# Attention with the values held in TensorE and the probabilities streamed, and the layer norm's scaling on ScalarE

### Which function is being tuned?

```python
def _layernorm(x, axis=-1, eps=1e-05):
    m = jnp.mean(x, axis=axis, keepdims=True)
    v = jnp.var(x, axis=axis, keepdims=True)
    return (x - m) / jnp.sqrt(v + eps)
...
        q = split_heads(query @ Wq + bq)
        k = split_heads(key @ Wk + bk)
        v = split_heads(value @ Wv + bv)
        scores = jnp.einsum('bhqd,bhkd->bhqk', q, k) / np.sqrt(HEAD_DIM)
        ...
        weights = jax.nn.softmax(scores, axis=-1)
        out = jnp.einsum('bhqk,bhkd->bhqd', weights, v)
        out = out.transpose(0, 2, 1, 3).reshape(B, -1, D_MODEL)
        return out @ Wo + bo
...
        h = jnp.einsum('becd,efd->becf', x, w1) + b1[None, :, None, :]
        h = jax.nn.gelu(h, approximate=False)
        y = jnp.einsum('becf,edf->becd', h, w2) + b2[None, :, None, :]
...
    x = x + jnp.tanh(g_xattn[0]) * _L0_xattn_ref(_layernorm(x, axis=-1), ctx_1024, ...)
    x = x + jnp.tanh(g_ffn[0]) * _L0_ffn_ref(_layernorm(x, axis=-1), ...)
```

### Which lines change?

The product of values and probabilities swaps its operands: 32 value columns of a pair are stationary and 128 tokens of probabilities stream. Four pairs write to four groups of 32 output partitions of the same columns, so the output is transposed already. A second set of products, with a stationary matrix of counted keys, writes each denominator to all 16 rows of its head. The reciprocal is taken of the 128 by 256 block of replicated denominators. The transposes of the attention output are gone; its high part is read from SBUF once all four tiles are normalised. The scaling of both layer norms moves from VectorE to ScalarE, with a small VectorE operation for minus mean times rstd.

```diff
             def weighted_values(g, t):
...
-                for j in range(PAIRS):
-                    last = mm(attn_ps[t % 2][:, j * PW:j * PW + PVN], probT[:, t % 2, j, :], vals[:, t, j * PW:j * PW + PVN],
-                              start=True, stop=True)
+                bank = attn_ps[t % 2]
+                for c in range(C):
+                    for weights, at in ((None, 0), (counted[:, :], D)):
+                        for j in range(QUADS):
+                            pair = c * QUADS + j
+                            lhs = vals[:, t, pair, :] if weights is None else weights
+                            last = mm(bank[j * PW:(j + 1) * PW, at + c * P:at + (c + 1) * P], lhs, probT[:, t % 2, pair, :],
+                                      start=True, stop=True)
                 last.then_inc(pv_ready, 1)
-
-            def o_transposed(g):
-
-                transposes(trans_ps, attn, o_ready, g * B, oT_ps_ready)
...
-                ffn_out(e, 2, 0, 2)
-                o_transposed(g)
-                ffn_out(e, 2, 2, 5)
+                ffn_out(e, 2, 0, 5)
...
             def o_hi(g):
-                for c in range(C):
-                    act.wait_ge(oT_ps_ready, g * C + c + 1)
-                    activation(oT_hi[:, c, :], trans_ps[c][:, :], ACT.Copy).then_inc(oT_hi_ready, 1)
+                act.wait_ge(o_ready, g * B + B)
+                for c in range(C):
+                    activation(oT_hi[:, c, :], oT[:, c, :], ACT.Copy).then_inc(oT_hi_ready, 1)
+
+            def scaled(g, n):
+
+                xg = group(g)
+                for t in range(B):
+                    if t % 2 == 0:
+                        act.wait_ge((mean1_ready, mean2_ready)[n], g * 2 + t // 2 + 1)
+                    activation(norm[:, t, :], xg[:, t, :], ACT.Identity, scale=rstd[:, n, t:t + 1],
+                               bias=neg_mean[:, n, t:t + 1]).then_inc((xn_ready, x1n_ready)[n], 1)
...
                 prob_out(g, 3)
+                if more:
+                    scaled(g + 1, 0)
                 o_hi(g)
                 if more:
                     x_hi(g + 1)
+                scaled(g, 1)
+                if more:
                     q_hi(g + 1)
                 f_hi(g)
...
             def normalise(g, t):
                 if t >= 2:
                     dve.wait_ge(o_ready, g * B + t - 1)
+                if t == 0:
+                    dve.wait_ge(oT_ready, g * C)
                 dve.wait_ge(pv_ready, g * B + t + 1)
-                pairs = attn_ps[t % 2][:, 0:PAIRS * PW].rearrange("p (j n) -> p j n", n=PW)
-                v.reciprocal(rden[:, t % 2, :].rearrange("p (j a) -> p j a", a=2), pairs[:, :, 2 * HD:PW]).then_inc(rden_done, 1)
+                v.reciprocal(rden[:, t % 2, :], attn_ps[t % 2][:, D:2 * D]).then_inc(rden_done, 1)
                 dve.wait_ge(rden_done, g * B + t + 1)
...
+                v.tensor_tensor(oT[:, :, t * P:(t + 1) * P], attn_ps[t % 2][:, 0:D].rearrange("p (c t) -> p c t", c=C),
+                                rden[:, t % 2, :].rearrange("p (c t) -> p c t", c=C), ALU.mult).then_inc(o_ready, 1)
```

More of the change, by code:

```diff
@@ L47 @@
 PAIRS = H // 2
-PW = 2 * HD + 2
-PVN = 96
+PW = 2 * HD
+QUADS = 4
 EPS = 1e-5
@@ L91, in build @@
         keys_lo = sb("keys_lo", [P, B, C, HG, K], F32R)
-        vals = sb("vals", [P, B, (PAIRS - 1) * PW + PVN])
+        vals = sb("vals", [P, B, PAIRS, PW])
+        counted = sb("counted", [P, PW])
+        rden = sb("rden", [P, 2, D])
         ident = sb("ident", [P, P])
@@ L110, in build @@
         smax = sb("smax", [P, 2, H])
-        rden = sb("rden", [P, 2, H])
+        neg_mean = sb("neg_mean", [P, 2, B])
         mcol_i = sb("mcol_i", [P, 1], I32)
@@ L123, in build @@
         kT = hid[:, 1, :].rearrange("p (c b k) -> p c b k", c=C, b=B)
+        oT = attn[:, :, :].rearrange("p b d -> p (b d)").rearrange("p (c t) -> p c t", c=C)
         bv_sb = attn[:, 0, :]
@@ L131, in build @@
         mrow_i = sb("mrow_i", [K, K], I32)
-        tri = sb("tri", [K, K])
-        ones = sb("ones", [P, P])
-        ident2 = sb("ident2", [K, 2, K])
+        tri = rden[0:K, 1, P:P + K]
+        ones = rden[:, 0, 0:P]
+        ident2 = rden[0:K, 1, 0:P].rearrange("p (a k) -> p a k", a=2)
         score_ps = [stack.enter_context(nc.psum_tensor(f"score_ps{i}", [P, TOK], F32)) for i in range(2)]
@@ L155, in build @@
         gate_ready, bo_ready, wq_ready, wo_ready = sem("gate_ready"), sem("bo_ready"), sem("wq_ready"), sem("wo_ready")
+        mean1_ready, mean2_ready = sem("mean1_ready"), sem("mean2_ready")
         ln1_var, rstd1_ready, xn_ready, xb_ready = sem("ln1_var"), sem("rstd1_ready"), sem("xn_ready"), sem("xb_ready")
@@ L160, in build @@
         pT_ps_ready, pT_ready, pv_ready, o_ready = sem("pT_ps_ready"), sem("pT_ready"), sem("pv_ready"), sem("o_ready")
-        oT_ps_ready, oT_hi_ready, oT_ready = sem("oT_ps_ready"), sem("oT_hi_ready"), sem("oT_ready")
+        oT_hi_ready, oT_ready = sem("oT_hi_ready"), sem("oT_ready")
         wo_ps_ready, x1_ready, ln2_var, rstd2_ready, x1n_ready, x1b_ready = sem("wo_ps_ready"), sem("x1_ready"), sem("ln2_var"), sem("rstd2_ready"), sem("x1n_ready"), sem("x1b_ready")
@@ L256, in _ @@
                              pattern=[[-1, P]], channel_multiplier=1).then_inc(pool_const, 1)
-            done(gp.memset(ident2[:, :, :], 0.0))
-            gp.affine_select(out=ident2[:, :, :], in_=ident2[:, :, :], compare_op=ALU.not_equal, fill=1.0, base=0,
+            done(gp.memset(ident2, 0.0))
+            gp.affine_select(out=ident2, in_=ident2, compare_op=ALU.not_equal, fill=1.0, base=0,
                              pattern=[[0, 2], [-1, K]], channel_multiplier=1).then_inc(pool_const, 1)
-            done(gp.memset(tri[:, :], 1.0))
-            gp.affine_select(out=tri[:, :], in_=tri[:, :], compare_op=ALU.is_ge, fill=0.0, base=0,
+            done(gp.memset(tri, 1.0))
+            gp.affine_select(out=tri, in_=tri, compare_op=ALU.is_ge, fill=0.0, base=0,
                              pattern=[[1, K]], channel_multiplier=-1).then_inc(pool_const, 1)
-            gp.memset(ones[:, :], 1.0).then_inc(pool_const, 1)
+            gp.memset(ones, 1.0).then_inc(pool_const, 1)
             done(gp.memset(head_of[:, :], 1.0))
@@ L271, in _ @@
             gp.memset(minus_half[:, :], -0.5).then_inc(pool_const, 1)
-            gp.memset(vals[:, :, :], 0.0).then_inc(vals_zero, 1)
+            gp.memset(vals[:, :, :, :], 0.0)
+            gp.memset(counted[:, :], 0.0).then_inc(vals_zero, 1)
             gp.memset(bv_w, 0.0).then_inc(vals_zero, 1)
@@ L344, in values_bias @@
                 for b in (half * 2, half * 2 + 1):
-                    dst = vals[:, b, 0:PAIRS * PW].rearrange("p (j n) -> p j n", n=PW)[:, :, 0:2 * HD]
-                    last = gp.tensor_tensor(dst, dst, bias, ALU.add)
+                    last = gp.tensor_tensor(vals[:, b, :, :], vals[:, b, :, :], bias, ALU.add)
                 last.then_inc(vals_ready, 1)
@@ L412, in _ @@
             pe.wait_ge(mask_ready, 1)
-            mm(attn_ps[0][0:K, 0:1], tri[:, :], mcol[0:K, :], start=True, stop=True)
-            mm(attn_ps[1][:, 0:1], ones[:, :], mcol[:, :], start=True, stop=True).then_inc(count_ps_ready, 1)
+            mm(attn_ps[0][0:K, 0:1], tri, mcol[0:K, :], start=True, stop=True)
+            mm(attn_ps[1][:, 0:1], ones, mcol[:, :], start=True, stop=True).then_inc(count_ps_ready, 1)
             pe.wait_ge(ctx_loaded, 16)
@@ L426, in context_transposed @@
                         last = mm(trans_ps[c][:, b * P:(b + 1) * P], ctx_sb[:, b, c * P:(c + 1) * P],
-                                  ident2[:, :, :].rearrange("p a k -> p (a k)"), start=True, stop=True)
+                                  rden[0:K, 1, 0:P], start=True, stop=True)
                 last.then_inc(ctx_ps_ready, 1)
@@ L457, in transposes, with first_free @@
                             last.then_inc(signal, 1)
+            def first_free(g):
+                return not (isinstance(g, int) and g == 0)
             def x_transposed(g):
+                if first_free(g):
+                    pe.wait_ge(o_ready, (g - 1) * B + B)
                 transposes(attn_ps, norm, xn_ready, g * B, xT_ps_ready)
@@ L593, in _ @@
             weighted_values(0, 3)
-            o_transposed(0)
             x_transposed(1)
@@ L675, in values_out @@
                     rows = slice(side * K, (side + 1) * K)
-                    dst = vals[rows, 2 * half:2 * half + 2, 0:PAIRS * PW].rearrange("p b (j n) -> p b j n", n=PW)
+                    dst = vals[rows, 2 * half:2 * half + 2, :, :]
                     src = attn_ps[half][rows, :].rearrange("p (b j n) -> p b j n", b=2, n=2 * HD)
@@ L729, in h_hi @@
                 activation(hT_hi[:, f, :], hid[:, f % 2, :], ACT.Copy).then_inc(h_hi_ready, 1)
+            scaled(0, 0)
             act.wait_ge(kT_ready, 1)
@@ L753, in _ @@
             prob_out(0, 3)
+            scaled(1, 0)
             o_hi(0)
             x_hi(1)
+            scaled(0, 1)
             q_hi(1)
```

(32 more changed lines are left out.)

### Where does the old version spend its time?

The page is one execution under the profiler, slowest core; times in us unless marked ns, Lnnn a source line. Parts: engine busy times, 40 slices in busy tenths (PEclk is TensorE's granted clock), DMA queues, the critical chain, the costliest instruction groups (busy, mean ns, idle before and its releaser), DMA issues.

```text
span 409.2 us, 7979 instructions
## 1 busy us (share of the span) xinstructions
PE 390.9 (96%) x2716; PEld 355.6 (87%) x2716; DVE 314.4 (77%) x632; ACT 228.6 (56%) x342; POOL 221.7 (54%) x273
## 2 busy tenths in 40 slices
PE   4989879999999999999999999999999999998997
PEld 4778758999889988999889988999889998898887
DVE  3999878597887789687986789687896789745461
ACT  1587266833876357833777346843767346841560
POOL 4679286055940869045950859035950859430740
PEclk9999979999999999999999999999999999999899
DMA  5940202102130021302130021302120021330101
GB/s 172 332 183 13 92 1 66 50 2 104 51 115 0 6 96 51 115 0 103 51 115 0 0 103 51 115 0 103 51 103 13 0 103 51 117 104 1 51 2 51
DMA packets 7742, 28.02 MB, mean 68 GB/s; under 512 B 1648, under 2 KB 3056, under 8 KB 5680
## 3 DMA queue, kind: packets, MB, share of 16 engines
q1 hardware_dynamic: 7728, 27.84, 18.9%
HBM read 23.65 MB, written 4.19 MB: 68 GB/s over the span
## 4 chain that ended last, share of the span: by engine, by line
issue 44%; POOL 26%; PE 19%; DVE 6%; POOLq 1%; DMA 1%; ACT 1%; SPq 1%; DVEq 0%
POOL w_lo L302 13%; POOL xs L290 4%; PE hid_ps L400 3%; PE hid_ps L405 3%; PE hid_ps L408 3%; PE attn_ps L507 3%; POOL rstd L281 3%; POOL xs L326 3%; POOL w_hi L298 3%; PE trans_ps L498 2%; PE score_ps L408 1%; DVE norm L841 1%; DMA xs<-in_x 1%; PE score_ps L400 1%; PE score_ps L405 1%
## 5 line engine op out<-in xcount | busy, mean ns | idle before, releaser
L281 POOL TENSOR_TENSOR rstd<-var_eps,minus_half 128x2 f32<-128x2 f32 x32 | 23.3, 745 | 154.3 <-DVE var_eps L832 154.2
L302 POOL TENSOR_TENSOR w_lo<-w_raw,w_hi 128x512 fp32r<-128x512 f32 x64 | 88.4, 1410 | 0.0
L906 DVE TENSOR_TENSOR hT_lo<-hid,hT_hi 128x512 fp32r<-128x512 f32 x64 | 61.1, 977 | 15.5 <-ACT hT_hi L729 15.3
L400 PE MATMUL hid_ps<-w_hi,hT_hi 128*128 128x256 f32 x240 | 71.3, 297 | 0.0
L408 PE MATMUL hid_ps<-w_hi,hT_lo 128*128 128x256 f32 x240 | 68.4, 285 | 0.0
L405 PE MATMUL hid_ps<-w_lo,hT_hi 128*128 128x256 f32 x240 | 68.3, 285 | 0.0
L721 ACT ACTIVATE hid<-hid_ps,b_sb 128x512 f32<-128x512 f32 x64 | 44.1, 689 | 34.4 <-DVE hT_lo L906 18.3
L507 PE MATMUL attn_ps<-vals,probT 128*128 128x96 f32 x512 | 60.4, 274 | 0.0
L507 PEld LDWEIGHTS attn_ps<-vals,probT 128*128 128x128 f32 x512 | 59.1, 192 | 0.0
L400 PE MATMUL hid_ps<-fT_hi,w_hi 128*128 128x512 f32 x128 | 52.8, 413 | 0.9 <-ACT fT_hi L715 0.7
L704 ACT ACTIVATE probT<-trans_ps 128x512 f32<-128x512 f32 x64 | 34.8, 595 | 28.3 <-PE trans_ps L498 27.7
(11 more groups left out here) (128 smaller groups left out, 823.9 us busy)
## 6 DMA issues: line engine op xcount, KB each, us to landing
w_raw<-in_w SPq DMA_DIRECT2D x16, 1024.0 KB, 4.8
out<-xs SPq DMA_DIRECT2D x7, 512.0 KB, 2.6
xs<-in_x SPq DMA_DIRECT2D x1, 3072.0 KB, 15.3
xs<-in_x SPq DMA_DIRECT2D x2, 512.0 KB, 5.2
b_sb<-in_b SPq DMA_DIRECT2D x8, 128.0 KB, 4.7
out<-xs SPq DMA_DIRECT2D x1, 384.0 KB, 2.3
probT<-in_ctx SPq DMA_DIRECT2D x1, 256.0 KB, 3.8
prob<-in_wk SPq DMA_DIRECT2D x1, 256.0 KB, 4.4
```

Of the source, the lines that this page charges most:

```text
L302: last = gp.tensor_tensor(lo[:, part], w_raw[:, part], hi[:, part].bitcast(F32), ALU.subtract)
L400: mm(o, w_hi, m_hi, start=start, stop=False)
L906: v.tensor_tensor(hT_lo[:, f, :], hid[:, f % 2, :], hT_hi[:, f, :].bitcast(F32), ALU.subtract).then_inc(h_ready, 1)
```

### What were the times without the change?

| What | Value |
|---|---|
| Time, 3 runs | 409.53 us (407.29 to 411.84) |
| Span of the profiled execution | 409.2 us |
| TensorE (PE) busy | 390.9 us, 96% |
| VectorE (DVE) busy | 314.4 us, 77% |
| ScalarE (ACT) busy | 228.6 us, 56% |
| GpSimd (POOL) busy | 221.7 us, 54% |
| Granted TensorE clock, mean | 0.987 of full speed |
| PE busy in the stretch 179 to 228 us | 48.88 of 49.00 us |
| DVE, ACT busy in the same stretch | 40.59 us, 28.50 us |

### Faster or slower?

The kernel now needs 12.8% more time.

The kernel after takes 461.47 us (median of 4 runs, 460.86 to 463.69) where the kernel before takes 409.7 us beside it: a ratio of 1.128, with a 95% interval from 1.123 to 1.134. It is slower by about 52 us. The forecast was 436 us; the ratio times 409.53 us is 462.0 us, just beyond the upper end of its range.

A forecast was written before the change was run, and what follows sets the result against it. The prediction took the kernel before to be bound by TensorE. Projection delay (2 to 4 us) and ScalarE's (about 1 us), together 3 to 4 us for 8 turns, less transposes, add some 26 us: 436 us, 8 in 10 between 410 and 462.

The forecast's parts named there:

- The price of the reciprocal: On VectorE, the reciprocal of 256 elements was to take about 1.9 us instead of 0.25; 32 tiles add 52 us.
- The rival in which it costs little more than a product of its shape: Part of the faster case, about 385 us: VectorE's reciprocal costs little more than 425 ns; faster by over 1% got 0.13.
- VectorE's spare time: VectorE has some 9 us to spare in a 49 us turn, but is nearly without a gap before the output projection.
- The delay of the output projection: Four reciprocals, 1.65 us more each, less 2.4 us of scaling and the transposes, start the projection 2 to 4 us later.
- ScalarE's delay of the feed-forward: ScalarE scales before taking the queries' and feed-forward's high parts, delaying the next hidden products by about 1 us.
- Less the transposes: On TensorE the output transposes go: 8.5 us in all, about 1 us a turn, taken off the added time.
- The column tiles: In the values product on TensorE, only about two column tiles overlap, so it costs what it costs now, 60.4 us.
- the rival forecast of 385 us: Four column tiles overlap, values product halves (minus 30 us, with transposes minus 38), reciprocal stays cheap; faster by over 1%: 0.13.
- The total of 26 us: Whole kernel: 3 to 4 us a turn for 8 turns, less the transposes, makes it some 26 us slower.

### Why was the prediction right in direction and too small in size?

**The main cause is the reciprocal of the replicated denominators, on VectorE's serial row between the values product and the output projection.** It takes 1.75 us a tile where the reciprocal of 16 denominators took 0.25 us. With a copy of the same shape (0.42 us) in its place, the division left out, the kernel takes 425.5 us instead of 461.5: 36 of the 52 us. Added alone to the kernel before, with TensorE's and ScalarE's work as it was, the same reciprocal makes it 475.1 us.

- **The price of the reciprocal: right, with some luck.** It was worked out from two rows, 150 ns for one element a partition and 252 ns for sixteen, as 1.9 us for 256. Measured: 1.75 us. But the row with one element is of another operation on 64 partitions, so it gave no slope of the reciprocal; from 16 to 256 elements that is 6.2 ns an element, near the 7 ns that were used. The rival in which it costs little more than a product of its shape (0.425 us) fell. The Trainium skill, "VectorE: DVE Perf Modes", section "First, the fixed hardware budget", says that the reciprocal is an iterative divide with a repeat count of 8. It gives no time; that a reciprocal costs more than a copy agrees with the trace, 1.75 against 0.42 us.

- **That VectorE's spare time would not hide it: right.** The forecast counted some 9 us to spare in a turn of 49 us; a turn was 46.3 us with 8.6 to spare. The change as a whole raised VectorE's load by only 29 us (314.4 to 343.7). But the spare time lay elsewhere in the turn. From the first normalisation to the copy of the attention output VectorE was already busy 9.58 of 10.61 us.

- **The delay of the output projection, said to be 2 to 4 us a turn: mis-sized, 4.5 us** (from the first reciprocal to the copy of the output 15.10 us, 10.61 before). The sum was four long reciprocals, less 2.4 us of scaling, less the transposes. What was left out is the operation that replaces the scaling. It touches two columns, so it was counted as nothing, but it takes 1.61 us for the two of this stretch, which lie inside a subtraction of GpSimd for the low part of the weights; away from it one took 0.15 us. With it the sum closes: 4 times 1.5 is 6.0, plus 1.6, less 2.4, less 0.75 us (the 0.8 us from the end of the last product to the copy before, less 0.04 us after) makes 4.45 us.

- **ScalarE's delay of the feed-forward, said to be about 1 us a turn: mis-sized, 2.4 us.** With the move alone the kernel before takes 425.7 us, 16.4 more, and a turn 48.7 us instead of 46.3. The step was the order: four operations of 0.7 us for the queries stand between the scaling and the feed-forward's high part. With two of them ahead of the scaling and two behind the high part it takes 415.2 us. In the kernel after, the part of the turn behind the copy grew by 2.6 us (38.3 against 35.7). With the long reciprocals kept and the scaling put back on VectorE it is still 36.7 us, so not all of the 2.6 us is ScalarE's.

- **"Less the transposes": the step that was wrong in kind.** The forecast took TensorE's saved time off a kernel in which, by its own argument, TensorE was already idling. Time saved on an engine that waits only makes the wait longer. The swapped product with a copy for the reciprocal, and with ScalarE's part undone, has some 3.8 us a turn less TensorE work than before (four times 0.7 us and 1 us of transposes), and takes 417.0 us against 408.6.

- **A cost that no sum had: where the low part of the output is read from.** Its two operands now both lie in SBUF. With the copy for the reciprocal, which brings it back beside GpSimd's subtraction of the weights, an operation took 1.37 us in the mean instead of 0.69, and TensorE waited 12.3 us in all for it; with the scaling back on VectorE as well, 1.22 us and 6.6 us. So the swapped product without its reciprocal had this against it too, and not only VectorE's full row; no run takes the two apart. In the kernel after it is hidden, at 0.69 us.

- **The column tiles, said to overlap only in twos: wrong, and nothing of it shows in the time.** They overlap in fours, as the rival forecast of 385 us had it. Eight records of 128 columns start within 0.22 us (27 ns a record; those of the full-width transposes, also 128 columns, start 0.11 us apart), and a tile's 32 records take 1.0 us where the 16 records before took 1.7. Counted once where they overlap, the records occupy TensorE for 35.2 us, against 60.4 before; the grouped busy times of their lines (27.9 and 27.2 us) add up to more, since neighbouring groups overlap. The Trainium skill, "TensorE: Matmul & The Clock Gate", section "Measured speedup vs the span model", gives 2.38 times for three column tiles. The trace shows more a tile, about four times the pace of full-width records with four tiles, even though each float32 product is two records in the same columns. No run has one column tile by itself to compare with.

- **The clock, not in the sum.** In each of seven turns of the kernel after, TensorE waits about 3 us for the last normalised tile, then transposes the next tokens and takes the output projection. This table of stretches of the kernel after (us, busy us of PE, PEld, DVE, ACT, POOL, then the granted clock, DMA share and GB/s) shows that wait and the stretch behind it:

```profile
205.00:208.00 3.00, 0.65 (x6) 0.66 (x7) 2.27 (x4) 1.67 (x4) 2.11 (x2) 1.00 0.00 0
208.00:212.00 4.00, 4.00 (x23) 4.00 (x22) 3.01 (x5) 1.45 (x3) 0.00 (x0) 0.57 0.77 262
```

  The granted clock is 0.57, most of the stretch at the lower level, 1.2 of 2.4 GHz, and products that start 0.12 us apart elsewhere start 0.21 us apart. Over the whole kernel the output projection occupies 66.4 us (22.9 + 21.8 + 21.7) instead of 55.1, 1.4 us a turn. It is a consequence of the wait and not a cause of its own; how much of it reaches the end of the kernel no run separates.

Together: a turn was to grow by 3 to 4 us and grew by 7.0. The mechanism was right. What failed were the sizes of two terms, the projection's delay (4.5 us and not 2 to 4) and ScalarE's (2.4 us and not 1), and the saving of 8.5 us that was taken off. The total of 26 us does not follow from the terms either: 8 turns of 3 to 4 us are 24 to 32 us, and 15.5 to 23.5 us less the 8.5 us of transposes, which the 2 to 4 us had already taken off once; and six full turns make only 42 of the 50 us between the two profiled spans, the start and the end the rest. The reciprocals are 36 us and ScalarE's part, where it can be seen by itself, 16 us. That these make 52 is partly chance, as they do not simply add. With the scaling put back on VectorE while the long reciprocals stay, the kernel takes 462.8 us, no less, since the four scalings then lie beside GpSimd's weight splitting and stretch from 2.4 to 4.3 us on the very row that is too long.

### What carries over to other kernels?

Before an engine's saved time is counted, ask what ends last once it is saved: here TensorE was 96% busy, yet VectorE's row behind the product was full to 90% of the same stretch, and some 3.8 us a turn of saved TensorE time bought nothing. When an intermediate moves from PSUM to SBUF, look at who else works on SBUF while it is read: with both operands in SBUF the same operation took twice as long and more beside GpSimd's work. Do not replicate what goes into a reciprocal, and price by its own row every small operation that takes the place of a large one, since on VectorE two columns cost 0.8 us beside GpSimd's work. When work moves to an engine with time to spare, look at what stands behind it in that engine's order: reordering four ScalarE operations was worth 10 us.

### What did the runs show of the hardware?

- A float32 reciprocal of 128 by 256 from PSUM took VectorE 1750 ns, 6.8 ns an element of a partition, and one of 128 by 16 took 252 ns; a copy of 128 by 256 took 417 ns, 1.6 ns an element.
- Four column tiles of 32 columns overlapped about fourfold for float32 products of 128 streamed columns: a record started every 27 ns, a full-width one every 0.11 us. The loads of their stationary operands went on beside them.
- VectorE operations from SBUF to SBUF stretched beside GpSimd's subtraction of the weights: four scalings of 128 by 256 took 4.33 us there, and 2.22 us in the second layer norm of a turn, away from it (though beside GpSimd's additions); the operation on two columns took from 0.15 to 1.33 us. Operations that read PSUM did not stretch: inside the same subtraction two differences of 128 by 512 took 1.29 us with one operand in PSUM and 3.11 us with both in SBUF. The Trainium skill, "SBUF — State Buffer", section "SBUF: two separate sides", says that the two engines share a pair of ports under an exclusive lock, which some VectorE operations take, those with two SBUF inputs among them. That fits these durations, though no run here removed GpSimd's work to show it.
